# Wavelet layer on one Trainium2 chip: synthesis on two row groups for two pairs at once, in batches of two

**Trace summary.** The page is one execution under the profiler, slowest core; times in us unless marked ns, Lnnn a source line. Parts: engine busy times, 40 slices in busy tenths (PEclk is TensorE's granted clock), DMA queues, the critical chain, the costliest instruction groups (busy, mean ns, idle before and its releaser), DMA issues.

```text
span 304.4 us, 4552 instructions; the slowest of 8 cores (303.2 to 304.4 us)
## 1 busy us (share of the span) xinstructions
PE 293.0 (96%) x1468; PEld 249.7 (82%) x1468; DVE 223.6 (73%) x317; ACT 121.8 (40%) x211; POOL 264.0 (87%) x214
## 2 busy tenths in 40 slices
PE   8699999999999999999999999999999999999990
PEld 3288888888888888888888888888888888888880
DVE  1367877778777787777877788777877778777770
ACT  2534443344434444344433444334443444433230
POOL 3599999999999999999999999999999999998460
PEclk9799999999999999999999999999999999999998
DMA  6999999999999899999898888999889856033127
GB/s 138 341 347 347 343 360 300 310 329 303 361 254 282 280 325 341 347 272 267 291 336 267 270 339 237 286 308 325 252 275 362 243 227 253 0 140 138 59 114 241
DMA packets 12884, 82.26 MB, mean 270 GB/s; under 512 B 1997, under 2 KB 2110, under 8 KB 3134
## 3 DMA queue, kind: packets, MB, share of 16 engines
q1 hardware_dynamic: 8010, 54.60, 56.9%
q10 hardware_dynamic: 4788, 27.35, 25.3%
q0 software_dynamic: 64, 0.03, 0.1%
HBM read 54.71 MB, written 27.26 MB: 269 GB/s over the span
## 4 chain that ended last, share of the span: by engine, by line
POOL 62%; issue 31%; DMA 3%; POOLq 1%; DVE 0%; ACT 0%; PE 0%
POOL x_lo L223 42%; POOL rec_lo L232 20%; DMA w_sb<-w_t 3%; POOLq L222 0%; POOLq L115 0%; DVE xt_sb L386 0%; POOL w_sb L216 0%; ACT x_hi L328 0%; PE proj_ps L287 0%; DVE warm_sb L357 0%; ACT w_hi L342 0%; POOLq L231 0%; DVE w_sb L358 0%
## 5 line engine op out<-in xcount | busy, mean ns | idle before, releaser
L271 PEld LDWEIGHTS rec_ps<-synthesis_sb,coefs_sb 81*128 81x128 f32 x832 | 146.9, 189 | 9.7
L271 PE MATMUL rec_ps<-synthesis_sb,coefs_sb 81*128 81x218 f32 (+2 forms) x832 | 154.6, 328 | 0.0
L232 POOL TENSOR_TENSOR rec_lo<-rec_sb,rec_hi 128x512 fp32r<-128x512 f32 x104 | 132.3, 1272 | 24.9 <-ACT rec_hi L336 24.8
L223 POOL TENSOR_TENSOR x_lo<-x_sb,x_hi 128x512 fp32r<-128x512 f32 x104 | 134.2, 1292 | 6.9 <-ACT x_hi L328 6.9
L336 ACT ACTIVATE rec_hi<-rec_sb 128x512 fp32r<-128x512 f32 x104 | 65.7, 632 | 165.3 <-DVE rec_sb L378 165.3
L378 DVE SCALAR_TENSOR_TENSOR rec_sb<-xt_sb,fine_sb,rec_ps 128x512 f32<-128x512 f32 x104 | 77.7, 747 | 60.1 <-PE rec_ps L271 60.1
L386 DVE SCALAR_TENSOR_TENSOR xt_sb<-proj_ps,bias_sb,xt_sb 128x512 f32<-128x512 f32 x104 | 78.0, 750 | 2.5 <-PE proj_ps L287 1.2
L365 DVE TENSOR_TENSOR coefs_sb<-coefs_ps,scale_sb 81x512 f32<-81x512 f32 x104 | 71.4, 687 | 4.7 <-PE coefs_ps L260 4.7
L328 ACT ACTIVATE x_hi<-x_sb 128x512 fp32r<-128x512 f32 x104 | 63.4, 614 | 0.8 <-DMA x_sb<-x_in 0.8
L255 PE MATMUL coefs_ps<-x_hi,analysis_lo 128*81 128x512 f32 x104 | 54.0, 519 | 1.9 <-ACT x_hi L328 1.9
L260 PE MATMUL coefs_ps<-x_lo,analysis_hi 128*81 128x512 f32 x104 | 41.9, 403 | 0.8 <-POOL x_lo L223 0.8
(11 more groups left out here) (14 smaller groups left out, 7.7 us busy)
## 6 DMA issues: line engine op xcount, KB each, us to landing
xt_sb<-xt_in SPq DMA_DIRECT2D x26, 1024.0 KB, 8.9
x_sb<-x_in SPq DMA_DIRECT2D x25, 1024.0 KB, 9.0
out<-xt_sb ACTq DMA_DIRECT2D x25, 1024.0 KB, 6.5
x_sb<-x_in SPq DMA_DIRECT2D x4, 256.0 KB, 5.5
out<-xt_sb ACTq DMA_DIRECT2D x4, 256.0 KB, 5.7
synthesis_sb<-synthesis_m SPq DMA_DIRECT2D x1, 69.0 KB
analysis_sb<-analysis_m ACTq DMA_DIRECT2D x1, 40.5 KB, 4.4
w_sb<-w_t POOLq DMA_DIRECT2D x2, 16.0 KB, 7.2
```

Source lines behind the costliest of these rows:

```text
L223: nc.gpsimd.tensor_tensor(x_lo[:, n % SPLIT_SETS, :], x_sb[:, g % X_SLOTS, w, :], x_hi[:, n % SPLIT_SETS, :].bitcast(fp32), ALU.subtract). ...
L232: nc.gpsimd.tensor_tensor(rec_lo[:, i, :], rec_sb[:, i, :], rec_hi[:, i, :].bitcast(fp32), ALU.subtract).then_inc(rec_lo_made, 1)
L271: mm = nc.tensor.matmul(rec_ps[:, n % REC_BANKS, begin:end], coefs_sb[:, g % COEF_SETS, w, p * PAIR:(p + 1) * PAIR], synthesis_sb[:, skip: ...
```

**Old kernel.**

| | before |
|---|---|
| time of the kernel, median | 306.43 us |
| the profiled execution: time, span of its slowest core | 306.19 us, 304.4 us |
| spans of the 8 cores, their mean granted clock | 303.2 to 304.4 us, 0.986 to 0.994 |
| TensorE matmul busy | 293.0 us (96%) x1468 |
| TensorE weight load busy | 249.7 us (82%) x1468 |
| VectorE busy | 223.6 us (73%) |
| ScalarE busy | 121.8 us (40%) |
| GpSimd busy | 264.0 us (87%) |
| chain that ended last | POOL 62%, issue 31%, DMA 3%, POOLq 1% |
| DMA | 82.26 MB, mean 270 GB/s, up to 363 GB/s in a slice of 7.6 us |

**Reference program.**

```python
def reference(x, component_weights, proj_w, proj_b):   # x: (8, 512, 207, 64) float32
    sig = x.transpose(0, 2, 3, 1).reshape(-1, T)        # one signal of 512 per node and channel
    a, details = sig, []
    for _ in range(3):                                  # 3 levels, filters of 8 taps
        a, d = _dwt(a)
        details.append(d)
    coeffs = [a] + details[::-1]                        # 4 components
    enh = [c * w[i] for i, c in enumerate(coeffs)]      # a weight per component and channel
    rec = enh[0]
    for d in enh[1:]:
        rec = _idwt(rec[:, :d.shape[-1]], d)
    xr = rec[:, :T].reshape(B, N, D, T).transpose(0, 3, 1, 2)
    return x + xr @ proj_w.T + proj_b
```

**Change tried.** The 81 coefficients are ordered by their place in time and cut into halves of 40 and 41, which lie on partitions 0 to 39 and 64 to 104 (zeros between). Each half reaches only 130 columns of time instead of 218. The first half of a pair is synthesised in one batch, the second half two pairs later, and the two kinds alternate on TensorE, on two row groups and in different PSUM banks. TensorE now works in batches of two: synthesis for two pairs, then projection, analysis, projection, analysis. PSUM banks are 2 for coefficients and 4 for the synthesis (3 and 3 before), buffers and the order of loads change, and VectorE makes the low part of every fourth mix, and of two windows at the start. Cut to its core:

```diff
-COEFS = sum(HALO_OF) + sum(CORE_OF)
-
-BEFORE, BEHIND = 42, 48
-REACH = BEFORE + WINDOW + BEHIND
+HALVES = (40, 41)
+HALF_AT = (0, 64)
+ROWS = HALF_AT[1] + HALVES[1]
+HALF_REACH = ((-42, 88), (46, 176))
+REACH = 130
...
+BATCH = 2
+BATCHES = STEPS // BATCH
+HALF_LAG = BATCH
+PROJ_LAG = 2 * BATCH
+AHEAD = 3 * BATCH
+LEAD = AHEAD + BATCH
...
 X_SLOTS = 4
-XT_SLOTS = 6
-SPLIT_SETS = 5
-COEF_BANKS = 3
+XT_SLOTS = 7
+X_BEFORE_XT = 3
+SPLIT_SETS = 6
+COEF_BANKS = 2
 COEF_SETS = 3
-REC_BANKS = 3
+REC_BANKS = 4
 REC_SETS = 4
 PROJ_BANKS = 2
-AHEAD = WINDOWS + 1
-PROJ_LAG = 2
-LEAD = AHEAD + 2
 WARM_UP = 6
+VECTOR_X_LOW = (1, 3)
...
+def analyses_of(b):
+    if b == 0:
+        return range(WINDOWS, AHEAD + BATCH)
+    return range(AHEAD + BATCH * b, min(AHEAD + BATCH * (b + 1), STEPS))
+def pairs_of(b, lag):
+    return range(max(BATCH * b - lag, 0), min(BATCH * (b + 1) - lag, STEPS))
+def windows_to_split(b):
+    return range(LEAD + BATCH * b, min(LEAD + BATCH * (b + 1), STEPS))
+def vector_splits_rec(n):
+    return n % PAIRS == PAIRS - 1
...
+    a = np.zeros((WINDOW, ROWS), np.float32)
+    s = np.zeros((ROWS, REACH), np.float32)
+    for at, (row, (i, k)) in enumerate(zip(coefficient_rows(), coefs)):
+        begin, end = HALF_REACH[at >= HALVES[0]]
+        a[:, row] = analysis[i][k, first:first + WINDOW]
+        s[row] = synthesis[i][first + begin:first + end, k]
...
                 if g >= X_SLOTS:
-                    sp.wait_ge(lo_made, (g - X_SLOTS + 1) * WINDOWS)
+                    by_pool, by_vector = x_lows((g - X_SLOTS + 1) * WINDOWS)
+                    sp.wait_ge(x_lo_by_pool, by_pool)
+                    sp.wait_ge(x_lo_by_vector, by_vector)
...
             for w in range(WINDOWS):
                 sp.dma_start(x_sb[:, 0, w, :], x_in[0, :, w, :]).then_inc(first_loaded[w], 16)
-            sp.dma_start(synthesis_sb[:, :], synthesis_m).then_inc(synthesis_loaded, 16)
-            load_x(1)
-            load_xt(0)
-            load_x(2)
-            load_xt(1)
-            for g in range(3, GROUPS + 1):
-                if g < GROUPS:
-                    load_x(g)
-                load_xt(g - 1)
+            for g in range(1, X_BEFORE_XT):
+                load_x(g)
+            for g in range(GROUPS):
+                load_xt(g)
+                if g + X_BEFORE_XT < GROUPS:
+                    load_x(g + X_BEFORE_XT)
+            for p in range(PAIRS):
+                sp.wait_ge(summed, LAST * PAIRS + p + 1)
+                sp.dma_start(out[LAST, :, p, :], xt_sb[:, LAST % XT_SLOTS, p, :]).then_inc(
+                    stored[LAST % XT_SLOTS], 16)
...
-            def synthesise(n):
-                g, p = n // PAIRS, n % PAIRS
-                pe.wait_ge(scaled, (g + 1) * WINDOWS)
-                if n >= REC_BANKS:
-                    pe.wait_ge(mixed, n - REC_BANKS + 1)
-                for w in range(WINDOWS):
-                    begin, end = max(w * WINDOW - BEFORE, 0), min((w + 1) * WINDOW + BEHIND, TIME)
-                    skip = begin - (w * WINDOW - BEFORE)
-                    mm = nc.tensor.matmul(rec_ps[:, n % REC_BANKS, begin:end],
-                                          coefs_sb[:, g % COEF_SETS, w, p * PAIR:(p + 1) * PAIR],
-                                          synthesis_sb[:, skip:skip + end - begin],
-                                          start=w == 0, stop=w == WINDOWS - 1, skip_group_check=True)
-                mm.then_inc(synthesised, 1)
+            def half(m, which, w):
+                g, p = m // PAIRS, m % PAIRS
+                rows = slice(HALF_AT[which], HALF_AT[which] + HALVES[which])
+                first = w * WINDOW + HALF_REACH[which][0]
+                begin, end = max(first, 0), min(first + REACH, TIME)
+                return nc.tensor.matmul(rec_ps[:, m % REC_BANKS, begin:end],
+                                        coefs_sb[rows, g % COEF_SETS, w, p * PAIR:(p + 1) * PAIR],
+                                        synthesis_sb[rows, begin - first:end - first],
+                                        start=which == 0 and w == 0, stop=which == 1 and w == WINDOWS - 1,
+                                        skip_group_check=True)
+            def synthesise(b):
+                for i in range(BATCH):
+                    m, before = BATCH * b + i, BATCH * b + i - HALF_LAG
+                    for w in range(WINDOWS):
+                        if m < STEPS:
+                            if w == 0:
+                                pe.wait_ge(scaled, (m // PAIRS + 1) * WINDOWS)
+                                if m >= REC_BANKS:
+                                    pe.wait_ge(mixed, m - REC_BANKS + 1)
+                            mm = half(m, 0, w)
+                            if w == WINDOWS - 1:
+                                mm.then_inc(half_synthesised, 1)
+                        if before >= 0:
+                            if w == 0:
+                                pe.wait_ge(half_synthesised, before + 1)
+                            mm = half(before, 1, w)
+                            if w == WINDOWS - 1:
+                                mm.then_inc(synthesised, 1)
...
+                by_pool, by_vector = rec_lows(n + 1)
+                if vector_splits_rec(n):
+                    pe.wait_ge(rec_lo_by_vector, by_vector)
+                else:
+                    pe.wait_ge(rec_lo_by_pool, by_pool)
...
-            for n in range(AHEAD):
+            for n in range(WINDOWS):
                 analyse(n)
             pe.wait_ge(synthesis_loaded, 16)
-            pe.wait_ge(w_hi_made, 1)
-            pe.wait_ge(w_lo_made, 1)
-            for n in range(STEPS + PROJ_LAG):
-                if n < STEPS:
-                    synthesise(n)
-                if n + AHEAD < STEPS:
-                    analyse(n + AHEAD)
-                if n >= PROJ_LAG:
-                    project(n - PROJ_LAG)
+            for b in range(BATCHES + 2):
+                if b <= BATCHES:
+                    synthesise(b)
+                if b == 2:
+                    pe.wait_ge(w_hi_made, 1)
+                    pe.wait_ge(w_lo_made, 1)
+                for pair, window in zip_longest(pairs_of(b, PROJ_LAG), analyses_of(b)):
+                    if pair is not None:
+                        project(pair)
+                    if window is not None:
+                        analyse(window)
...
-                if n + LEAD < STEPS:
-                    copy_high(n + LEAD)
-                copy_rec(n)
-
-                if n % WINDOWS == 3 and n // WINDOWS >= 1:
-                    store(n // WINDOWS - 1)
-            for p in range(PAIRS):
-                act.wait_ge(summed, LAST * PAIRS + p + 1)
-                act.dma_start(out[LAST, :, p, :], xt_sb[:, LAST % XT_SLOTS, p, :]).then_inc(
-                    stored[LAST % XT_SLOTS], 16)
+                copy_x(n)
+            act.wait_ge(w_loaded, 2 * 16)
+            nc.scalar.activation(w_hi[:, :], w_sb[:, :], ACT.Copy).then_inc(w_hi_made, 1)
+            for b in range(BATCHES + 1):
+                for n in windows_to_split(b):
+                    copy_x(n)
+                for n in pairs_of(b, HALF_LAG):
+                    copy_rec(n)
+                if b % 2 == 0 and b >= 4:
+                    store(b // 2 - 2)
...
             def mix(n):
-                g, p = n // PAIRS, n % PAIRS
+                g, p, i = n // PAIRS, n % PAIRS, n % REC_SETS
                 dve.wait_ge(synthesised, n + 1)
                 if p == 0:
                     dve.wait_ge(xt_loaded[g % XT_SLOTS], (g // XT_SLOTS + 1) * 16)
                 if n >= REC_SETS:
-                    dve.wait_ge(projected, n - REC_SETS + 1)
-                nc.vector.scalar_tensor_tensor(rec_sb[:, n % REC_SETS, :], xt_sb[:, g % XT_SLOTS, p, :],
+                    by_pool, by_vector = rec_lows(n - REC_SETS + 1)
+                    dve.wait_ge(rec_lo_by_pool, by_pool)
+                    if by_vector > 0:
+                        dve.wait_ge(rec_lo_by_vector, by_vector)
...
+            split_x(1)
+            split_x(3)
...
-            for n in range(AHEAD):
+            for n in range(WINDOWS):
                 scale(n)
-                if n == 0:
+            dve.wait_ge(columns_loaded, 2 * 16)
+            for b in range(BATCHES + 2):
+                for n in pairs_of(b, HALF_LAG):
+                    mix(n)
+                for pair, window in zip_longest(pairs_of(b, PROJ_LAG), analyses_of(b)):
+                    if pair is not None:
+                        add_up(pair)
+                    if window is not None:
+                        scale(window)
+                if b == 0:
                     dve.wait_ge(w_hi_made, 1)
                     nc.vector.tensor_tensor(w_lo[:, :], w_sb[:, :], w_hi[:, :].bitcast(fp32),
                                             ALU.subtract).then_inc(w_lo_made, 1)
-            dve.wait_ge(columns_loaded, 2 * 16)
-            for n in range(STEPS + PROJ_LAG):
-                if n < STEPS:
```

(97 more changed lines are left out.)

42 lines of the change are left out of this document (24 added, 18 removed).

**After the run.** The edit saved 6.7% of the run time.

The changed kernel took 286.33 us (median of 4 runs, 283.69 to 287.62) against 306.68 us before in the same comparison. The ratio is 0.933, with a 95% interval of 0.926 to 0.940: 6.7% faster. Ratios leave out slow executions, in which some cores show a lower granted clock; medians are of all.

A forecast was written before the change was run, and what follows sets the result against it. The prediction took TensorE to bound the steady part, with GpSimd close behind; synthesis savings less some waiting gave 2.45 us a step, 104 x 0.28 = 29 us less, so 278 us, range 259 to 312 us.

The forecast's parts named there:

- TensorE bounds the kernel: Steady part, where the change acts: TensorE sets the step of 2.73 us, of which synthesis takes 1.21 us.
- The two row groups run at once: Synthesis on TensorE: if both groups really run at once, matmuls stand for 475 columns, and 1.21 us becomes about 0.74 us.
- The synthesis of a pair, put at 0.9 us for 1.21: TensorE's synthesis with sixteen weight loads, 1.5 us two at a time, partly overlapped: about 0.9 us, saving 0.3 us.
- some waiting: Pairwise order of the steady part: adds an unsized wait, with 2.45 us a step taken after a 2.4 us estimate.
- GpSimd falls by 36 us to 228 us: GpSimd's busy time: loses 26 low parts of 1272 ns and two of the start, from 264.0 to about 228 us.
- VectorE rises to 243 us and the transfers need 242 us: VectorE gains 28 operations of 687 ns, from 223.6 us; transfers move 82.26 MB at 340 GB/s; neither allows much below 255 us.
- The sum, 2.45 us a step and 278 us: Whole kernel: 104 steps each 0.28 us shorter, 29 us less in all, giving 278 us.
- The way to the other side: Synthesis loads of both row groups follow one another, 3.0 us a pair; kernel about 335 us; chance of slower 0.29.

**Why the prediction was right, and where it was not.**

**The main cause.** The time fell from 306.68 to 286.33 us because TensorE, which bounds the kernel, runs the synthesis on two row groups at the same time. The two load their weights side by side, a new pair of loads every 0.11 us, and sixteen instructions of one row group alone take 1.94 us where 32 of both take 1.98. With the synthesis put back on the full array and all else left as changed, the kernel took 308.89 us, 0.55% more than the kernel before beside it; with the same instructions not alternating between the row groups it took 322.47 us. The synthesis of two pairs takes 2.53 us on the full array, 2.72 us on two row groups without alternation, and 1.98 us with it. The batch of two is a condition for the gain: in batches of one the same alternation took 306.9 us beside 307.02 us for the kernel before (ratio 0.9953).

**TensorE bounds the kernel: right.** It was said that TensorE sets the 2.73 us step and would go on doing so. The chain that ended last in the kernel before was 62% GpSimd, but GpSimd was busy for 46.42 of 50 us in the middle of the kernel and TensorE for all 50, and with GpSimd relieved and the synthesis on the full array two steps still took 5.43 us. After the change the chain is 90% TensorE, and the step is 2.49 us.

**The two row groups run at once: right. The synthesis of a pair, put at 0.9 us for 1.21: right in direction, too low in size.** It was 0.99 us, so 0.22 us was saved and not 0.3. The prediction saw that sixteen loads per pair would count for more than the columns. It took 0.9 us between the columns' 0.74 us and 1.5 us for loads two at a time at their recorded 189 ns, without working it out. The loads do go two at a time, but a row group takes the next one after 0.11 us and not after 0.19: eight times 0.11 us is the 0.9 us. That the figure hit this part was luck. With half the columns the block of two pairs still took 1.93 us; with half the weights as well 1.08 us.

The term that was missing is the fixed cost of a block of row-group work: one block of two pairs is 2 x 2.69 - 4.98 = 0.40 us cheaper than two blocks of one pair. On the full array the same comparison gives 2 x 2.73 - 5.43 = 0.03 us. About 0.20 us of it, 0.1 us a pair, lies in the 1.98 us of the block, and makes 0.99 us out of 0.9. The prediction had no term for it but "some waiting", and it lies on TensorE's path. What differs at the entry of a block can be seen in its loads, though no run gives that its share of the cost. In the kernel before, the first load of a synthesis started 0.23 us ahead of its matmul (151.42 us); after the change load and matmul start together, at 150.28 us:

```profile
151.19 1.46 PEld L271 LDWEIGHTS rec_ps<-synthesis_sb,coefs_sb 81*128 81x128 f32 x8
```

The Trainium skill, "TensorE: Matmul & The Clock Gate", section "Step-by-step: what each phase is for", says that the time of a weight load scales with its column count and that the row count does not matter. By that rule, loads of 40 rows are no cheaper than loads of 81, and halving the width halves them; the trace agrees, with 0.11 us from one load of a row group to the next at 128 columns and 0.058 us at 64. The Trainium skill, "TensorEngine Tiling (Array Packing)", section "Key Properties", says that a change of tiling mode drains TensorE. The trace agrees that such a change has a price, 0.40 us for a block here; that a drain is what costs it no run isolates.

**GpSimd falls by 36 us to 228 us: wrong.** It fell to 246.1 us. The number of operations moved was right, but their neighbours grew: while VectorE makes a low part from two SBUF tiles, an operation of GpSimd takes up to 2132 ns instead of 1298. With all low parts of the mix back on GpSimd, the kernel took the same 286.33 us. The Trainium skill, "GPSIMD Engine Reference", section "1. Specifications", names contention with VectorE's instructions that have two SBUF inputs on the shared interfaces; VectorE's low part is such an instruction, and the trace agrees.

**VectorE rises to 243 us and the transfers need 242 us: near enough, and not the limit.** VectorE was busy for 239.1 us. From 50 to 200 us the transfers ran at 324 to 325 GB/s and not at the 340 of the early slices of the page before; at 324 GB/s the 82.39 MB need 254 us, which is still less than the span. In the chain VectorE has 1% and the transfers 6%.

**The sum, 2.45 us a step and 278 us: a step that was 0.04 us too short, and then a difference beyond the step.** The measured 2.49 us are 4 us more over 104 steps. The span fell by 22.6 us where 0.24 us over 104 steps would be 25: the first and the last block have work for one row group only and still take 1.95 and 1.94 us, a cost of starting the second halves two pairs later that the prediction had no term for. The median run is 2.6 us above the profiled one (283.69 us), whose slowest core had 281.8 us; in the other three runs the slowest core had 283.9 to 285.7 us at granted clocks of 0.975 to 0.981, where the profiled one had 0.992. The range of 259 to 312 us held the time.

**The way to the other side, loads of the two row groups one after another at 189 ns for 335 us: it did not come.** The loads of the two row groups start together. The price was wrong too: the next load of a row group follows after 0.11 us. Even with four matmuls of one row group after another the kernel took 322.47 us.

**What to carry to other kernels.**

Two row groups paid here because the full array was bound by its columns (0.185 us for 218 of them) and both groups load and stream at once. The gain ends where the loads of one row group set the pace: count, for each row group, its loads times their width beside its columns, and take the price of a load from the spacing of starts and never from its recorded duration. Alternate the row groups instruction by instruction, and put the row-group work into long blocks, as each block had a fixed cost of 0.40 us. If one half of the work lags behind the other, the first and the last block are half empty and cost as much as full ones. Before moving work from GpSimd to VectorE, ask whether both will read two SBUF tiles at the same moment, and whether the engine that is relieved was on the path at all.

**What the runs showed of the hardware.**

- Weight loads of two row groups (40 and 41 rows) run at the same time: two recorded loads of 0.19 us lie within 0.19 to 0.20 us. Within a row group the next load starts 0.11 us later with 128 weight columns and 0.058 us later with 64, at a granted clock of 1.00, while the loads are recorded with 187 and 135 ns. Halving the columns that stream past (130 to 65) changed a block of 32 by 0.05 us.
- In the last block sixteen instructions of one row group took 1.94 us, in a full block 32 of both took 1.98 us.
- On the full array, instructions of 218 columns start 0.185 us apart and one of 170 took 0.14 us.
- A block of row-group matmuls between full-array ones costs 0.40 us beyond its instructions, by the comparison of blocks of one pair with blocks of two; the same comparison on the full array gives 0.03 us.
- An operation of GpSimd on two SBUF tiles grows from 1.3 to up to 2.1 us when one of VectorE's with two SBUF inputs (0.68 us) falls into it: more than the length of the other.
- The granted clock of the start differs between cores of one execution. In the kernel with blocks of one pair, core 4 ran at half speed (1.2 GHz of 2.4) from 20 to 35 us; its clock fell within the first 20 us, in which its TensorE was busy for 14.22 us and that of core 6 for 16.69. Core 6 ran at full speed from the start; both have a step of 2.69 us later. The windows of core 4 and of core 6 (busy us of each engine with its instructions, then granted clock, DMA share, GB/s):

```profile
0.00:20.00 20.00, 14.22 (x33) 7.32 (x34) 5.81 (x10) 6.27 (x11) 9.26 (x12) 0.79 0.82 229
20.00:35.00 15.00, 15.00 (x70) 10.36 (x72) 6.25 (x10) 3.45 (x6) 6.61 (x6) 0.50 1.00 342
```

```profile
0.00:20.00 20.00, 16.69 (x74) 9.50 (x75) 8.48 (x15) 7.00 (x13) 8.91 (x13) 1.00 0.87 284
20.00:35.00 15.00, 15.00 (x127) 10.93 (x129) 13.00 (x18) 7.33 (x13) 14.75 (x12) 1.00 1.01 346
```

Core 4 got 70 matmuls through in the 15 us in which core 6 got 127.
